# Gated delta rule layer: the queries' product with the state moved behind the solve's product, with ScalarE's two copies in the same order

## The edit

TensorE's product qS of a chunk goes from directly behind kS to behind w, so that one piece of projection now stands between kS and w, and qS and another piece between w and the state's update. ScalarE makes its copy of w first and then the four scaled copies of qS; its piece of other work (`more()`) that stood between the two copies now stands ahead of both. VectorE's program is the same.

```diff
--- before.py
+++ after.py
@@ -631,7 +631,7 @@
 
                     if c > 0:
                         drained(pe, f"dSodd{c - 1}", n)
-                    for name, rows_of in ((f"kS{c}", keys), (f"qS{c}", queries)):
+                    def with_state(name, rows_of):
                         until_free(pe, name, n)
                         for p in range(NP):
                             for hp in range(2):
@@ -640,6 +640,8 @@
                                                rows_of[:, p, c, hp, :], S[:, b, h, :],
                                                start=True, stop=True)
                         fill(name, n, mm)
+
+                    with_state(f"kS{c}", keys)
                     more()
 
                     if c == 0:
@@ -652,6 +654,7 @@
                             mm = pe.matmul(bank[7][half(hp), p * D:(p + 1) * D], uc[half(hp), c * NP + p, :],
                                            ys[half(hp), p, :], start=True, stop=True)
                     fill(f"w{c}", n, mm)
+                    with_state(f"qS{c}", queries)
                     if c == 1:
                         normalised_output(n, 0)
                     more()
@@ -845,6 +848,10 @@
                     more()
                 for c in range(NCH):
 
+                    more()
+                    until_filled(act, f"w{c}", n)
+                    cp = act.activation(ws[:, :, :], bank[7][:, :].rearrange("p (q d) -> p q d", q=NP), ACT.Copy)
+                    empty(f"w{c}", n, cp)
                     until_filled(act, f"qS{c}", n)
 
                     after(act, "o_square", n, c)
@@ -853,10 +860,6 @@
                         cp = act.activation(qs[:, p, :], bank[5][:, p * D:(p + 1) * D], ACT.Copy,
                                             scale=ex[:, t % 2, b * NU + u:b * NU + u + 1])
                     empty(f"qS{c}", n, cp)
-                    more()
-                    until_filled(act, f"w{c}", n)
-                    cp = act.activation(ws[:, :, :], bank[7][:, :].rearrange("p (q d) -> p q d", q=NP), ACT.Copy)
-                    empty(f"w{c}", n, cp)
                     more()
                     if c == 0:
                         more()
```

## The computation

```python
def step(S, inp):
    q_i, k_i, v_i, kc_i, g_i, dm_i = inp
    attn = jnp.where(keep_low, q_i @ jnp.swapaxes(k_i, -1, -2) * dm_i, 0.0)
    v_n = v_i - kc_i @ S
    out = q_i * jnp.exp(g_i)[..., None] @ S + attn @ v_n
    g_last = g_i[..., -1]
    S = S * jnp.exp(g_last)[..., None, None] + jnp.einsum('bhck,bhcv->bhkv', k_i * jnp.exp(g_last[..., None] - g_i)[..., None], v_n)
    return (S, out)
```

## Baseline

| | |
|---|---|
| time, median of 3 | 4758.67 us (4757.43 to 4758.68) |
| profiled execution | 4770.05 us, span 4768.3 us |
| granted TensorE clock, mean | 0.964 of full speed |
| busy: TensorE (PE) | 4150.8 us, 87% |
| busy: VectorE (DVE) | 3535.7 us, 74% |
| busy: ScalarE (ACT) | 2201.5 us, 46% |
| busy: GpSimd (POOL) | 1085.7 us, 23% |
| chain that ended last | PE 61%, DVE 21%, ACT 11%, issue 6% |
| 300 to 4300 us | TensorE busy 3651.36 of 4000 us |

### One profiled run, no edit

The page is one execution under the profiler, slowest core; times in us unless marked ns, Lnnn a source line. Parts: engine busy times, 40 slices in busy tenths (PEclk is TensorE's granted clock), DMA queues, the critical chain, the costliest instruction groups (busy, mean ns, idle before and its releaser), DMA issues.

```text
span 4768.3 us, 130151 instructions
## 1 busy us (share of the span) xinstructions
PE 4150.8 (87%) x55424; PEld 3253.3 (68%) x55488; DVE 3535.7 (74%) x8266; ACT 2201.5 (46%) x5962; POOL 1085.7 (23%) x973
## 2 busy tenths in 40 slices
PE   1999999999899999999999999999998999998576
PEld 1777777777777777777777777777777777776443
DVE  4777787777777777777777877777777777776587
ACT  2554445444544454444444544444444444443254
POOL 1222222222222222222222222222222222222110
PEclk9999999999999999999999999999999999999788
DMA  3000000000000000000000000000000000000132
GB/s 111 6 15 15 11 15 11 15 13 13 15 15 13 13 15 11 15 11 15 15 13 12 15 11 15 11 15 15 15 11 15 11 15 11 15 11 19 49 133 106
DMA packets 54689, 104.94 MB, mean 22 GB/s; under 512 B 10720, under 2 KB 10720, under 8 KB 53600
## 3 DMA queue, kind: packets, MB, share of 16 engines
q1 hardware_dynamic: 54112, 96.61, 6.0%
HBM read 63.04 MB, written 33.55 MB: 20 GB/s over the span
## 4 chain that ended last, share of the span: by engine, by line
PE 61%; DVE 21%; ACT 11%; issue 6%; DMA 1%; POOL 0%; SPq 0%; DVEq 0%; ACTq 0%; POOLq 0%
PE bank L558 22%; PE bank L608 13%; PE bank L696 9%; DVE S L1155 5%; DVE cv L1013 4%; PE bank L596 3%; PE bank L639 3%; PE bank L666 2%; PE bank L652 2%; ACT cv L795 2%; PE bank L503 1%; DVE tc L1138 1%; DVE o L1163 1%; DVE zg L930 1%; ACT raw L790 1%
## 5 line engine op out<-in xcount | busy, mean ns | idle before, releaser
L558 PE MATMUL bank<-xnh,wq 128*128 128x256 f16 x12288 | 1547.2, 278 | 2.9 <-DVE zg L930 2.5
L1013 DVE SCALAR_TENSOR_TENSOR cv<-raw,cw,cv 128x256 f32<-128x256 f32 x2304 | 1105.9, 540 | 534.6 <-ACT border L798 533.0
L558 PEld LDWEIGHTS bank<-xnh,wq 128*128 128x128 f16 x12288 | 1150.1, 99 | 223.6 <-issue 49.0
L1427 POOL TENSOR_TENSOR lc<-at,cst 128x512 f32<-128x512 f32 x320 | 440.6, 1382 | 611.0 <-DVE at L1106 356.7
L1448 POOL TENSOR_TENSOR orr<-ov,half_neg 128x4 f32<-128x4 f32 x128 | 130.2, 1017 | 1712.4 <-DVE ov L1184 1712.4
L839 ACT ACTIVATE pc<-bank 128x512 f32<-128x512 f32 x320 | 193.7, 605 | 697.4 <-PE bank L608 696.8
L696 PE MATMUL bank<-wo,hT 128*128 128x512 f32 x1024 | 457.3, 600 | 3.7 <-DVE hT L1196 3.7
L608 PEld LDWEIGHTS bank<-tc,lc 64*64 64x64 f32 x10240 | 333.6, 137 | 146.9 <-issue 140.9
L608 PE MATMUL bank<-tc,lc 64*64 64x64 f32 x10240 | 375.6, 224 | 38.7 <-issue 28.9
L608 PE MATMUL bank<-pc,uc 64*64 64x64 f32 x8192 | 294.0, 221 | 110.5 <-issue 104.3
L608 PEld LDWEIGHTS bank<-pc,uc 64*64 64x64 f32 x8192 | 260.6, 134 | 172.7 <-issue 152.2
(11 more groups left out here) (170 smaller groups left out, 6544.7 us busy)
## 6 DMA issues: line engine op xcount, KB each, us to landing
xin<-in_L_attn_x SPq DMA_DIRECT2D x64, 256.0 KB, 2.6
xs<-in_L_attn_x SPq DMA_DIRECT2D x64, 256.0 KB, 2.6
x_after_attention<-xs SPq DMA_DIRECT2D x64, 256.0 KB, 2.0
wq<-x_after_attention SPq DMA_DIRECT2D x10, 1024.0 KB, 5.7
out<-wq SPq DMA_DIRECT2D x10, 1024.0 KB, 4.3
wq<-in_L_attn_W_qkvz SPq DMA_DIRECT2D x4, 2048.0 KB, 28.3
qk<-x_after_attention SPq DMA_DIRECT2D x6, 1024.0 KB, 5.7
out<-qk SPq DMA_DIRECT2D x6, 1024.0 KB, 4.3
```

Of the source, the lines that this page charges most:

```text
L558: mm = pe.matmul(bank_of(name, t)[:, j * B * P:(j + 1) * B * P], wqh[:, k, h, wi, sel * D:(sel + 1) * D], xnh[:, xi, k, :, :], start=(k == ...
L1013: dve.scalar_tensor_tensor(out=acc, in0=inp, scalar=cw[:, f + j, tap:tap + 1], in1=acc, op0=ALU.mult, op1=ALU.add).then_inc(s["conv_step"], 1)
L1427: pool.tensor_tensor(lc[:, lev % 2], at[:, :, :], level_mask(lev), ALU.mult).then_inc(s["L_ready"], 1)
```

## On the chip

Slower: a run takes 0.91% more time than it did.

The changed kernel takes 4802.85 us (median of 4, 4800.64 to 4805.05) against 4758.68 us: ratio 1.0091, 95% interval 1.0074 to 1.0109, so 44 us slower. The profiled execution took 4805.05 us, span 4803.3 us. (That of before, 4770.05 us, lay 11 us above its own median, so the two spans differ by 35 us only.)

The account below looks back on a forecast made before the run. It took TensorE as nearly always at work, its few waits in a loop through VectorE, TensorE and ScalarE. Row 1's +0.1 and row 0's +2.1 us make +2.2 a pair, 70 us, less a fifth: 4815 us, range 4750 to 4850.

Parts of the forecast that it names:

- the fifth taken off: Whole run: a fifth off the summed 70 us, for waits elsewhere that swallow part of the loss.
- What the old place had hidden: Directly behind kS: the queries' product, 0.97 us of TensorE, hides the time VectorE needs for ys there.
- Row 1, +0.1 us forecast: Batch row 1, both chunks from kS on: a gain in chunk 0 given back in chunk 1, together +0.1 us.
- Chunk 0 was to gain 0.8 us: Batch row 1, chunk 0: the state's update comes at about 2035.2 instead of 2036.07, a gain of 0.8 us.
- the 0.97 forecast: Batch row 1, chunk 1: ys arrives last already, so the product's 0.97 us falls behind w and is given back.
- Row 0, chunk 0, +0.65 us forecast: Batch row 0, chunk 0: nothing waited; w gains 0.3 us and the product costs 0.97, so +0.65 us.
- w's gain: Batch row 0, chunk 0: w waits only for ys, which ends at 2099.81, and gains 0.3 us.
- Row 0, chunk 1, +1.5 us forecast: Batch row 0, chunk 1: product and copy put gate z's tanh and the state behind it some 1.5 us later.

Follow-up runs that it names:

- run 177: Not a run's label: the words are "over the whole run 177 us", the solves' time at half clock in the kernel before, against 96 us after.

## Looking back

### Why the prediction was right

The forecast was 4815 us, slower. It came from a sum over the steps of a pair of tiles (one of batch row 0, one of row 1), +2.2 us a pair or 70 us in all, less a fifth for waits that would swallow some of it. The kernel took 4802.85 us against 4758.68, 0.9% more. From the keys' product (kS) of chunk 0 to the scores of the next tile, the stretch that the change touches, the trace shows +2.26 us a pair, 72 us over 32 pairs. The mechanism was right; that both numbers came so close is in part luck. Row 1 was put 0.4 us too dear and row 0 0.4 us too cheap, which cancels, and the fifth taken off came true for another reason than the one given (last point).

- **The main cause.** TensorE, which works through its program in order, now runs the queries' product between w (the solve's inverse times VectorE's right-hand side ys) and the state's update, which needs ScalarE's copy of w. In batch row 0 TensorE had no wait there that the product could fill, so the update came 1.05 us later behind w in chunk 0 (2.41 to 3.46 us) and 1.06 us later in chunk 1 (2.88 to 3.94 us): in the tile looked at the product holds TensorE for 1.03 us, from 2126.46 to 2127.49. With the change in row 0's tiles alone the kernel took 4863 us against 4761 us; with it in row 1's alone 4725 us. The loss is row 0's. The Trainium skill, "PSUM — Partial Sum Buffer", section "Engine vs sequencer instructions", says that matmuls start and complete in program order; the trace agrees, with the product at 2126.46 us behind w at 2125.44 and ahead of the update at 2128.90.
- **What the old place had hidden.** The argument was that the product, directly behind kS, covered the time that VectorE needs for ys. It did: in chunk 0 of the row 0 tiles looked at, ys starts 1.8 us after kS in both kernels, and w's waits for it rose from 32 to 127 us between 300 and 4300 us, while the update's wait for w's copy, 55 us, went.
- **Row 1, +0.1 us forecast, -0.29 measured.** Chunk 0 was to gain 0.8 us, because the product goes into a wait for w's copy; it gained 0.96 between w and update, and the stages on either side became 0.35 shorter. Of these 0.35 some 0.15 are the clock: in the kernel before, 10 us of the whole run between this update and the next kS were at half clock, in the changed one none. The cause of the other 0.20 is open. Chunk 1 lost 0.84 of the 0.97 forecast, and the way to the next tile 0.14, which is the clock too (1 us of the whole run at half clock there before, 11 us after).
- **Row 0, chunk 0, +0.65 us forecast, about +0.96 measured from kS to update.** The mis-sized term is w's gain: without the product ahead of it w was to start 0.3 us earlier and started 0.09 us earlier. The forecast let w start when ys ends; in the tiles looked at it starts 0.34 us behind that end before (2099.81 to 2100.15) and 0.26 us behind it after (2125.18 to 2125.44).
- **Row 0, chunk 1, +1.5 us forecast, +1.59 measured:** 1.06 at the update and 0.53 behind it, where VectorE's gate z waits for a tanh that ScalarE runs behind the product's copy (2.04 us before and 3.61 us after in the two tiles looked at), and VectorE updates the state only behind that gate.
- **The share of each engine's order.** With ScalarE's new order alone the kernel took 4785 us: w to update becomes 1.05 us shorter in row 1 and stays as it was in row 0, and the way from row 0's last update to the next tile's scores becomes 1.00 us longer. With TensorE's new order alone it took 4988 us, because w's copy then waits behind a late product and its copy. So ScalarE's order is no cause of the loss in row 0's update, and without it TensorE's order would have cost 226 us instead of 44.
- **The fifth taken off for slack** was the weak step: no wait swallowed the loss. The solve (from the scores to kS, in which the change moves nothing) became 1.30 us a pair shorter, 42 us in all, because TensorE spent less time at half clock there: over the whole run 177 us of the solves before and 96 us after. A solve without such a stretch took the same in both kernels, 41.1 us in row 1 and 40.0 us in row 0; with one, a solve of row 1 in the kernel before took 41.9 to 42.7 us. At half clock twelve matmuls took 2.74 us instead of 1.48, so such a stretch loses nearly half of its length; by that the 81 us between the kernels are worth some 40 us, an estimate that meets the 42. When two waits of TensorE were filled with idle matmuls in both kernels, the half clock between 300 and 4300 us fell from 188 to 34 us and from 102 to 68 us, both became faster (4694 and 4774 us), and the change cost 80 us instead of 44. That these stretches hang on TensorE's waits is shown; why the changed kernel met fewer of them is not. After the same wait of 2.17 us the clock fell in one kernel's tile and not in the other's, and kernels that differ only behind kS had between 102 and 222 us of it. The Trainium skill, "TensorE: Matmul & The Clock Gate", section "What's actually happening", says that the throttled state is the default and that activity releases it; the runs with filler agree, the two levels by the granted clock being 0.50 and 1.00.

### What to carry to other kernels

Work that is moved out of one gap fills another only if that gap exists: read, for each kind of tile, which wait ends last on both sides of the new place. Here one kind of tile had a wait of 1.83 us to spend and the other had none, and making the change only where the wait was turned a loss of 0.9% into a gain of 0.75%, of which the stages that were changed make about half (0.59 us a pair, 19 of 36 us) and the clock in the solve the rest (134 us at half clock there instead of 177). Before a change is judged by its total, compare the stages that it doesn't touch: a clock that follows the waits can move those as much as the change moves its own.

### What was not expected of the hardware

Waits of 1.4 to 2.2 us on an engine that is busy 91% of the time (3651 of 4000 us) are already followed, in some tiles, by stretches at half clock, and twelve matmuls then take 2.74 us instead of 1.48. Eight idle matmuls in one wait of each pair, and eight and five in another, none of any use, made the kernel before 1.4% faster (4693.85 against 4762.17 us).
